# Transposing x tile by tile, one PSUM bank per tile, and moving twelve sums of head halves among the last mixings

## The diff under test

The transposes go tile by tile: the four blocks of a tile fill one bank, and each tile has its own release, by a semaphore that VectorE raises after each tile (`x_tile` after the norms, `l3_x` in layer 3). ScalarE's copy of a bank then writes four runs of 125 columns, 625 apart, where it wrote 500 in a row. In layer 3 the sums of heads 0 to 5 for tiles 0 and 1 (twelve of the forty) go between the first of the last six mixings and the other five.

```diff
-        def transposes(tile):
-
-            for b in range(KD * NT):
-                k, t = divmod(b, NT)
-                mm = nc.tensor.transpose(PS[:, b // 4, b % 4 * T:(b % 4 + 1) * T], tile[0:T, t, k * P:(k + 1) * P], identT)
-                if b % 4 == 3:
-                    mm.then_inc(xt_psum, 1)
+        def transposes(pe, tile, there=None, base=0):
+
+            for t in range(NT):
+                if there is not None:
+                    pe.wait_ge(there, base + t + 1)
+                for k in range(KD):
+                    mm = nc.tensor.transpose(PS[:, t, k * T:(k + 1) * T], tile[0:T, t, k * P:(k + 1) * P], identT)
+                mm.then_inc(xt_psum, 1)
+
+        def turned_bank(t):
+
+            return PS[:, t, 0:KD * T].rearrange("p (k n) -> p k n", n=T)
+
+        def columns_of(tile, t):
+
+            return tile[:, 0:KD * N].rearrange("p (k n) -> p k n", n=N)[:, :, t * T:(t + 1) * T]
...
-                nc.scalar.copy(to[:, b * 4 * T:(b + 1) * 4 * T], PS[:, b, 0:4 * T]).then_inc(xt_ready, 1)
+                nc.scalar.copy(columns_of(to, b), turned_bank(b)).then_inc(xt_ready, 1)
...
-                if store:
-                    ins.then_inc(tile_normed, 1)
+                ins.then_inc(tile_normed if store else there, 1)
             if not store:
-                ins.then_inc(x_ready, 1)
-                dve.wait_ge(x_ready, turn + 1)
+                dve.wait_ge(there, base + NT)
+                dve.sem_inc(x_ready, 1)
...
-            dve_norm(dve, 0)
+            dve_norm(dve, 0, there=x_tile, base=0)
...
-            pe.wait_ge(x_ready, 1)
-            transposes(xN)
+            transposes(pe, xN, x_tile, 0)
...
-            dve_norm(dve, 2)
+            dve_norm(dve, 2, there=l3_x, base=0)
...
-            pe.wait_ge(x_ready, 3)
             for q in (score_psum, turn_psum):
                 pe.sem_inc(q, 2)
             with pe.Fori(0, LAYERS) as l:
-                pe.wait_ge(l3_x, l + 1)
-                transposes(xN)
+                transposes(pe, xN, l3_x, l * NT)
...
-                for n in range(STEPS - MIX_LAG, STEPS):
+                def add_halves(t, h):
+                    return t_.matmul(PS[0:T, t, h * HD:(h + 1) * HD], mixed_t[h % 2][:, h // 2, t * T:(t + 1) * T], fold,
+                                     start=True, stop=True)
+
+                mix(STEPS - MIX_LAG)
+                pe.wait_ge(score_out, through(l * STEPS + STEPS - 1))
+                pe.wait_ge(mixed_out, l * HEADS + HEADS - 2)
+                pe.wait_ge(fold_ready, 1)
+                for t in range(2):
+                    for h in range(HEADS - 2):
+                        add_halves(t, h)
+                for n in range(STEPS - MIX_LAG + 1, STEPS):
                     mix(n)
-                pe.wait_ge(score_out, through(l * STEPS + STEPS - 1))
                 pe.wait_ge(mixed_out, (l + 1) * HEADS)
-                pe.wait_ge(fold_ready, 1)
                 for t in range(NT):
-                    for h in range(HEADS):
-                        mm = t_.matmul(PS[0:T, t, h * HD:(h + 1) * HD], mixed_t[h % 2][:, h // 2, t * T:(t + 1) * T], fold,
-                                       start=True, stop=True)
+                    for h in range(HEADS - 2 if t < 2 else 0, HEADS):
+                        mm = add_halves(t, h)
                     mm.then_inc(heads_psum, 1)
 
-            pe.wait_ge(x_ready, 4)
-            transposes(xN)
+            transposes(pe, xN, x_tile, 2 * NT)
...
-            dve.sem_inc(l3_x, 1)
             v.tensor_copy(enc, xN[0:T, :, :])
...
-                    v.tensor_tensor(xN[0:T, t, :], xN[0:T, t, :], v_tmp[:, t, :], ALU.add).then_inc(tile_added3, 1)
-                dve.wait_ge(tile_added3, (l + 1) * NT)
-                dve.sem_inc(l3_x, 1)
+                    v.tensor_tensor(xN[0:T, t, :], xN[0:T, t, :], v_tmp[:, t, :], ALU.add).then_inc(l3_x, 1)
+                dve.wait_ge(l3_x, NT + (l + 1) * NT)
             dve.wait_ge(l3_rows, 64)
-            dve_norm(dve, 3, ln_g, ln_b)
+            dve_norm(dve, 3, ln_g, ln_b, there=x_tile, base=2 * NT)
```

More of the change, by code:

```diff
@@ L379, in program @@
         x_ready = sem("x_ready")
+        x_tile = sem("x_tile")
         p1_in = sem("p1_in")
@@ L446, in program @@
         tile_out = sem("tile_out")
-        tile_added3 = sem("tile_added3")
         mlp_in = sem("mlp_in")
@@ L587, in pe_front @@
             pe.wait_ge(x_in, 16)
-            transposes(xN)
+            transposes(pe, xN)
             pe.wait_ge(outside_ready, 1)
@@ L787, in act_front @@
                 act.wait_ge(xt_psum, b + 1)
-                nc.scalar.copy(x_hi[:, b * 4 * T:(b + 1) * 4 * T], PS[:, b, 0:4 * T]).then_inc(xt_ready, 1)
+                nc.scalar.copy(columns_of(x_hi, b), turned_bank(b)).then_inc(xt_ready, 1)
             round_matrix(act, 0)
@@ L916, in dve_front @@
             for b in range(NT):
-                at = slice(b * 4 * T, (b + 1) * 4 * T)
-                ins = v.tensor_tensor(x_lo[:, at], PS[:, b, 0:4 * T], x_hi[:, at].bitcast(F32), ALU.subtract)
+                ins = v.tensor_tensor(columns_of(x_lo, b), turned_bank(b), columns_of(x_hi, b).bitcast(F32), ALU.subtract)
             ins.then_inc(x_split, 1)
@@ L968, in dve_count_all, with dve_norm @@
                                         coef[:, ds(c, 1), :].broadcast_to([T, n, COEF]), ALU.mult).then_inc(all_made, 1)
-        def dve_norm(dve, turn, scale_row=None, shift_row=None, enc_tiles=None, store=False, stats=None):
+        def dve_norm(dve, turn, scale_row=None, shift_row=None, enc_tiles=None, store=False, stats=None, there=None, base=0):
             v = nc.vector
@@ L1131, in dve_l1 @@
             link(dve, ins)
-            dve_norm(dve, 1)
+            dve_norm(dve, 1, there=x_tile, base=NT)
             for t in range(NT):
@@ L1748, in act_l3 @@
                     act.wait_ge(xt_psum, 2 * NT + l * NT + b + 1)
-                    nc.scalar.copy(xT[:, b * 4 * T:(b + 1) * 4 * T], PS[:, b, 0:4 * T]).then_inc(xt_ready, 1)
+                    nc.scalar.copy(columns_of(xT, b), turned_bank(b)).then_inc(xt_ready, 1)
                 act.wait_ge(bias_in, l * 64 + 64)
@@ L1911, in dve_l3 @@
                 ins = v.bn_stats(stat[0:T, t, :], xN[0:T, t, :])
-            dve_norm(dve, 4, ln_g, enc_tiles=enc, stats=ins)
+            dve_norm(dve, 4, ln_g, enc_tiles=enc, stats=ins, there=x_tile, base=3 * NT)
             dve_norm(dve, 5, store=True)
```

## What the kernel has to compute

```python
x = _layernorm(x + _L0_gnn_ref(...))   # 16 relation matrices, segment sums, relu
x = _layernorm(x + _L1_gnn_ref(...))   # low-rank product, weighted adjacency, relu
x = _layernorm(x + _L2_gnn_ref(...))   # edge messages, two batch-normed matmuls
x = _layernorm(x + _L3_gnn_ref(...))   # attention, below
...
# layer 3: N=625, H=8 heads of D=64, C=512, L=2 rounds
enc = x
for l in range(L):
    q = (x @ Wq[l] + bq[l]).reshape(N, H, D)
    k = (x @ Wk[l] + bk[l]).reshape(N, H, D)
    v = (x @ Wv[l] + bv[l]).reshape(N, H, D)
    a = (q[dst] * k[src]).sum(-1) * scale
    ...                                  # softmax over the edges of each dst: alpha
    agg = jax.ops.segment_sum(alpha[:, :, None] * v[src], dst, num_segments=N).reshape(N, C)
    x = agg + (x @ Ws[l] + bs[l]) + enc
x = layer_norm(x, ln_g, ln_b)
x = jax.nn.relu(x @ W1 + b1) @ W2 + b2 + x
x = layer_norm(x, ln_g, ln_b)
return x + enc
```

## The kernel as it stood

| what | value |
|---|---|
| time, median of 3 runs | 1506.46 us (1503.03 to 1510.89) |
| the profiled execution's own time | 1497.1 us |
| its span | 1495.3 us |
| TensorE matmul busy (PE) | 1311.1 us (88%) |
| VectorE busy (DVE) | 811.5 us (54%) |
| ScalarE busy (ACT) | 536.3 us (36%) |
| mean granted TensorE clock | 0.937 of full speed |

### Profiler output for the unedited kernel

How to read it: one execution, slowest core, us unless ns; L and a number is a source line. 1 busy time by engine, 2 the same in 40 slices (tenths; PEclk the granted TensorE clock), 3 DMA queues, 4 the chain that set the end, 5 groups by cost and what they waited for, 6 DMA issues and landing times. The chain is left out here.

```text
span 1495.3 us, 19581 instructions
## 1 busy us (share of the span) xinstructions
PE 1311.1 (88%) x6454; PEld 970.7 (65%) x6454; DVE 811.5 (54%) x1429; ACT 536.3 (36%) x1095; POOL 210.4 (14%) x239
## 2 busy tenths in 40 slices
PE   4799999999999999750999999995989999898792
PEld 3588778788788788530655555664558875687551
DVE  4899343443533433651988878204447644676414
ACT  1223232222322322200655656224327632474200
POOL 0212200000000000003777676000000000000000
PEclk9899989999999999875999999997999989999797
DMA  3000012011111110414777777002410105001000
GB/s 113 30 2 1 1 35 71 35 38 67 35 65 40 52 53 0 173 35 130 195 208 206 203 196 196 16 41 91 107 67 1 57 12 147 0 0 57 0 1 34
DMA packets 49356, 105.04 MB, mean 70 GB/s; under 512 B 27808, under 2 KB 27936, under 8 KB 44811
## 3 DMA queue, kind: packets, MB, share of 16 engines
q1 hardware_dynamic: 36251, 61.44, 13.1%
q0 software_dynamic: 13040, 42.74, 9.9%
HBM read 92.64 MB, written 2.56 MB: 64 GB/s over the span
## 5 line engine op out<-in xcount | busy, mean ns | idle before, releaser
L1188 POOL DMA_INDIRECT arena<-x_plus_b_e,src_now x163 | 164.4, 1009 | 80.0 <-issue 40.2
L888 DVE TENSOR_TENSOR h_tmp<-PS,b_row 125x512 f32<-125x512 f32 x80 | 55.3, 692 | 172.3 <-PE PS L573 172.3
L573 PE MATMUL PS<-mat_hi,x_hi 128*125 128x512 f32 x340 | 137.8, 405 | 6.5 <-DVE mat_lo L867 4.2
L1447 DVE TENSOR_TENSOR arena<-PS,arena 125x512 f32<-125x512 f32 x160 | 110.1, 688 | 49.4 <-issue 24.5
L573 PE MATMUL PS<-mat_lo,x_hi 128*125 128x512 f32 x340 | 136.5, 402 | 0.0
L573 PE MATMUL PS<-mat_hi,x_lo 128*125 128x512 f32 x340 | 136.0, 400 | 0.0
L1247 PE MATMUL PS<-arena,hot_dst 125*128 125x512 f32 (+1 forms) x160 | 88.3, 634 | 35.9 <-DVE hot_dst L1464 35.5
L626 PE MATMUL PS<-keyed,hot_src 125*128 125x286 bf16 (+21 forms) x1215 | 112.5, 245 | 0.0
L626 PEld LDWEIGHTS PS<-keyed,hot_src 125*128 125x128 bf16 x1215 | 94.9, 98 | 19.7 <-issue 0.8
L1233 PE MATMUL PS<-w_e_hi,attr_t 128*125 128x512 f32 x160 | 96.5, 603 | 0.0
L1772 ACT ACTIVATE xT<-xT,arena 125x625 f32<-125x625 f32 x80 | 65.5, 818 | 75.0 <-DVE arena L1868 75.0
(11 more groups left out here) (231 smaller groups left out, 2596.8 us busy)
## 6 DMA issues: line engine op xcount, KB each, us to landing
xT<-in_L_W_rel SPq DMA_DIRECT2D x16, 1024.0 KB, 4.9
annex<-in_L_W SPq DMA_DIRECT2D x3, 2048.0 KB, 12.0
xT<-in_edge_attr SPq DMA_DIRECT2D x85, 62.5 KB
b_row<-in_L_b_rel SPq DMA_DIRECT2D x16, 250.0 KB
arena<-x_plus_b_e,src_now POOLq DMA_INDIRECT x163, 4.0
xN<-in_x SPq DMA_DIRECT2D x2, 1250.0 KB
annex<-in_L_Wq SPq DMA_DIRECT2D x2, 1024.0 KB, 8.4
annex<-in_L_Wk SPq DMA_DIRECT2D x2, 1024.0 KB, 9.4
```

The lines of the kernel that those rows point to most:

```text
L573: mm = nc.tensor.matmul(PS[0:T, bank, :], a[:, at:at + T], b[:, k, :], start=(k == 0 and n == 0), stop=(k == KD - 1 and n == 2))
L888: v.tensor_tensor(h_tmp[:, t % 3, :], PS[0:T, bank_of(side, t), :], b_rows[1 - side][:, :], ALU.add).then_inc(biased, 1)
L1188: g.indirect_dma_start(out=x_src[:, j, :], out_offset=None, in_=xb_rows, in_offset=bass.IndirectOffsetOnAxis(ap=src_now[:, half, j:j + 1], ...
L1447: v.tensor_tensor(msg_in[0:T, j % 4, :], PS[0:T, edge_bank(j), :], x_src[0:T, j, :], ALU.add).then_inc(msg_sum, 1)
```

## Timing with the edit

Run time went down by 1.2%.

| | before | after |
|---|---|---|
| time, median | 1504.74 us (1499.58 to 1510.89, 4 runs) | 1487.78 us (1480.85 to 1489.06, 4 runs) |
| ratio, with its 95% interval | | 0.9876 (0.9827 to 0.9926) |
| the profiled execution's own time, span | 1497.1 us, 1495.3 us | 1489.06 us, 1487.3 us |
| mean granted clock in it | 0.937 | 0.939 |

The kernel became 17 us faster by the medians, and the interval reaches from 11 to 26 us. The two profiled executions differ by only 8 us, which has to be explained too.

The account below looks back on a forecast made before the run. TensorE was taken to bound the kernel, standing idle for VectorE before each turning of x; 1.55 + 2.7 + 2.6 + 1.9 + 2.4 = 11.2 us off 1506.46 gave 1495 us, range 1486 to 1503 us.

Parts of the forecast that it names:

- the clock's: Transposes between layer 3's rounds: if the granted clock holds at 1.00, up to about 2 us more, left to the range.
- the strided copies: ScalarE's copies of the transposes' banks: they move as many elements as before, so they were given nothing.
- Before the MLP: Five scaled tiles take 3.40 us, 0.68 each; TensorE can start after the first, so 2.7 us go.
- At layer 2's end: Four of five scaled tiles hidden, 1.9 us, and TensorE's wait of 0.69 us after the last gone: 2.6 us.
- At layer 0's end: The same line of code as at layer 2's end runs here: an estimated 1.9 us off.
- The twelve sums: Layer 3, both rounds: 2.69 us of sums moved into a 1.18 us wait, 1.5 us overhang; net 1.2 us, twice: 2.4 us.
- Between the rounds: Layer 3: the first four tiles turn during the sums, which takes out the 1.55 us between sums and transposes.
- The strongest way to a slower kernel: Layer 3, both rounds: short sums between mixings bring the clock to 0.50; 20 us more, 1515 us; chance of slower 0.04.

## Afterwards

### Why the prediction was right

The forecast was 1495 us with a range of 1486 to 1503 us and a gain of 11.2 us; measured were 1487.78 us and a ratio of 0.9876 (0.9827 to 0.9926). It was right in its direction and in its mechanism, and the measured time lies near the fast end of the range. One term was too small, the clock's, which was left to the range and not put into the sum. The 11.2 us were taken off 1506.46 us, the median of three executions; with the fourth the kernel before had 1504.74 us.

The main cause of the gain is that TensorE no longer waits until VectorE has finished all five tiles of x before it transposes the first. With tile-wise release and the sums left where they were, the kernel took 1488.22 us, a ratio of 0.9896 (0.9865 to 0.9926). With the new order of blocks alone, and the wait for all of x kept, it took 1503.29 us, a ratio of 0.9999 (0.9974 to 1.0024). The two differ only in that wait. So neither the bank per tile nor the strided copies matter to within some 4 us; as forecast, the copies cost nothing more (0.58 us each in either form).

The terms, one by one, from the traces:

- Before the MLP 2.7 us were to go with the wait for four scaled tiles. TensorE started 0.80 us after VectorE had begun the first tile, where it was 3.46 us. The stretch from VectorE's last subtraction in layer 3 to the MLP's first matmul went from 30.7 to 27.9 us when the early start joined the moved sums, and from 31.9 (with the new order alone) to 28.8 us without them: 2.8 and 3.1 us.
- At layer 2's end 2.6 us were forecast, and TensorE started 2.5 us sooner after VectorE's first tile; the stretch from there to the first projection went from 7.8 to 5.7 us, 2.1 us, because the transposes took 4.43 us at a granted clock of 0.50 where they had taken 4.04 us. At layer 0's end 1.9 us were estimated, and the start moved by 1.8 us; the stretch to layer 1's first matmul went from 7.6 to 5.1 us, 2.5 us, with the transposes at 3.81 us where they had taken 4.43 us.
- The twelve sums were to win 1.2 us in each round: 2.69 us of work off the end, less 1.5 us by which it delays the last head's mixings. Ahead of the MLP the moved sums alone won 1.3 us (32.0 to 30.7), and on top of the early start 0.9 us there and 1.3 us between the rounds.
- Between the rounds the pause of 1.55 us was to go, and it did: the 28 sums left end at 1203.54 us and the transposes run on without a wait.
- The clock was the term that was sized too small. "Up to about 2 us more" was left to the range for transposes at a granted clock of 1.00. Between the rounds they went from 4.43 to 2.32 us, and the projections behind them, which the forecast left out, from 35.8 to 33.8 us, because in the kernel before the clock had stayed at 0.50 for 4 us into them. That is 4.1 us.

Together the five stretches of the kernel after (from layer 0's end to layer 1, from layer 2's end to layer 3, between the rounds, the second round's projections, and from the last subtraction to the MLP) are 15.7 us shorter than in the execution of before (2.5 + 2.1 + 5.0 + 2.0 + 4.1), beside a measured 17 us. Some 4 us of it are the clock's. They are not certain in each execution. Five executions with a pause of 1.5 to 1.9 us between the rounds were profiled. In the kernel before, and in one with five sums done an extra time, the clock fell in the pause and stayed at 0.50 into the projections. In two with the sums moved and the wait for all of x kept it fell only during the transposes, which then took 3.7 to 3.8 us. In the kernel with the new order alone it stayed at 1.00. Without the pause it stayed at 1.00 in all three kernels that were profiled (the change, the change without the moved sums, and the change with the wait for all of x put back in layer 1). That the pause brings the clock down rests on these eight executions; it isn't shown beyond them. Against the execution with a pause whose clock held, the gain of the five stretches is 11.4 us, close to the 11.2 us that were added up. That it comes so close is in part luck: the terms of layer 2's end (2.6 us forecast, 2.1 us measured) and of layer 0's end (1.9 and 2.5 us) err by about as much in opposite directions.

The clock's part in the measured times may be larger than in these traces. In the session of the experiments the kernel before was granted 0.936 on the mean of 19 executions, the change without the moved sums 0.944 (6 executions) and the change with layer 1 held 0.942 (4 executions). How much of that comes of the change, the runs don't show.

That the two profiled executions differ by only 8.0 us is mostly TensorE's clock elsewhere. In the kernel after, layer 1's matmuls took 18.8 us instead of 15.5, and the first round's projections 35.9 us instead of 33.8, both at a lower granted clock (5.4 us). Another 1.4 us went in layer 2's edge messages, which took 262.9 to 266.5 us in the eight profiled executions, and the rest is spread over small differences. Such slow stretches come without the change too. Four executions of programs that are the same up to the end of layer 3's first round, none with the early start, took 15.5, 15.5, 20.2 and 21.7 us for layer 1's matmuls, and one of them took 35.9 us for the first round's projections; with the early start layer 1's matmuls took 15.5 us in one kernel and 18.8 us in the other. The Trainium skill, page "TensorE: Matmul & The Clock Gate", section "Part 1: The HAM clock gate", says that how many matmuls run at the lower clock before it rises varies between runs of one kernel. These executions agree in that the same layer 1 work, at different granted clocks, took between 15.5 and 21.7 us.

The strongest way to a slower kernel was that the short sums among the mixings bring the clock down. They didn't: the last head's mixings took 3.42 us against 3.64 us before, and the 28 sums behind them 6.33 us, about 28 fortieths of the 8.96 us that forty took.

What the moved sums are worth by themselves is settled only in part. Two sessions gave ratios of 0.9923 (0.9896 to 0.9950) and 0.9963 (0.9941 to 0.9985). The traces show 2.5 us of work off the path and some 3 us of clock between the rounds, which is the second ratio. Filling TensorE's gap ahead of the last head's mixings doesn't do it: with five sums done twice in that gap, and none moved, the kernel took 1501.5 us, a ratio of 1.0005 (0.9983 to 1.0028). Nor do the two parts of the change add up: by the medians the early start alone gained 15.7 us, the sums alone 5.7 and 11.5 us, and both together 17 us. Both parts by themselves take time from the clock between the rounds, which can be won only once; whether that is all of the overlap isn't shown.

### What to carry to other kernels

Where one engine finishes a tensor in pieces and the next needs only one piece to begin, order the consumer's work by the producer's pieces and release each one; where nothing else holds the consumer, what is won is the producer's time for all pieces but one, at each such place (here a start 1.8 to 2.7 us sooner behind five scaled tiles), and it can be read from the timeline beforehand. A pause of TensorE ahead of dense work can be worth more than its length: look in the trace whether the clock falls in it or behind it, and count the matmuls at the lower clock as well, until the trace shows the clock back (here 4.1 us beside a pause of 1.55 us, and nothing in one execution of five). One profiled execution is one sample of the clock, so compare the stretches that the change touches, and look at the same stretch in several kernels before a loss elsewhere is put down to the change.

### What the runs showed of the hardware

- TensorE's granted clock fell to 0.50 in a pause of only 1.55 us (kernel before, between the rounds: 1.00 in the sums, 0.75 over the pause, 0.50 over the transposes), and in layer 1 of the kernel after it was 0.57 over a stretch in which PE was busy for 3.92 of 4.00 us. With a pause of 1.51 us it once stayed at 1.00, and with one of 1.57 us it twice fell only after the transposes had begun.
- The spread of one kernel, which goes along with its granted clock, is as large as the change. The kernel before, unchanged, was timed from 1494.67 us at a mean granted clock of 0.945 to 1511.68 us at 0.929 in one session.
- Twenty transposes took 2.32 us at a granted clock of 1.00 and 4.43 us at 0.50. At 1.00 ScalarE's copies of the five banks, 2.49 us back to back, are the longer of the two.
